# One head-pair's maxima turned and shifted a few stages later, in an attention kernel on one core

## The chip, the cores and the metric

The kernel runs on one core of one Trainium2 chip. The metric is the device time of the whole program in microseconds, the median of repeated runs. TensorE is called PE here, VectorE DVE, ScalarE ACT, GpSimd POOL, and SyncE SP.

## The reference, cut to what matters

The program is a two-layer network on 16 x 256 tokens of width 128 (gated linear attention, a 64-expert layer, causal attention, an 8-expert layer). The change touches the causal attention of the second layer only:

```
k_rope = rotary(c_kv @ W_k_rope);  q_rope = rotary(x @ W_q_rope)
scores = einsum('bqhd,bkhd->bhqk', q, k) + einsum('bqr,bkr->bqk', q_rope, k_rope)[:, None]
scores = where(causal, -inf, scores / sqrt(HD + DR))      # HD 8, DR 32, 16 heads
w = softmax(scores);  attn = einsum('bhqk,bkhd->bqhd', w, v)
```

## The kernel before, in words

The second layer's attention works on 8 groups of 512 tokens (two sequences each) and, within a group, on 8 duos of two heads. A duo is handled in these steps, each a function on its engine:

- SP's `fill` brings queries and keys of the two heads into `S`, a ring of four duos.
- PE's `max_scores` (L1828) computes the scores once, query rows on partitions, in four units (two heads x two sequences), with matmuls L1841 and a mask matmul L1843. DVE's `maxima` reduces each unit (L1306); behind the fourth unit three small operations (L1312, L1314, L1316) write the duo's negated maxima, in two parts, to `ms`.
- PE's `turn_maxima` (L1846) transposes `ms` into 16 rows of bank 7 (L1854). ACT's `shift_rows` (L876) copies them to `mT` (L881) and issues a small DMA (L883) that puts them as two extra rows into the query side of `S`, so that the second scores come out with the maximum subtracted.
- PE's `scores` (L1856) computes the scores again, keys on partitions, in four units n = 0 to 3 (L1867, L1868, for n of 2 and 3 also L1870). The first unit waits for the DMA of the shift row: `pe.wait_ge(s_shift[r], ...)`. ACT's `exponentials` (L887) follow unit by unit in two banks, so unit n waits for exponential n - 2. POOL's `masked` writes zeros over the upper triangle of units 0 and 1; units 2 and 3 have a mask matmul instead.
- PE's `values` (L1873) multiplies with V (L1884, L1888), one duo behind. For every second duo ACT copies the sums (`raw_out`), PE's `turn_values` (L1893) transposes them into bank 7 (L1903), and DVE's `divide` (L1325, L1328) normalizes them.

Bank 7 is shared by `turn_maxima` and `turn_values`. So `turn_values` has a wait for ACT's copy of the maxima turned last:

```
pe.wait_ge(s_raw, n + 1)
pe.wait_ge(s_mT, g * ND + (2 * m + 5 if m < 2 or within(g, NG - 1) else ND))
```

`m` is the pair, with `turned(i)` calling it in slot i for m = (i - 3) // 2 modulo 4. In slot 3 this asks for 5 copies of the group, those of duos 0 to 4; in slots 5, 7 and 1 for those up to duo i + 1.

The order on each engine is written out by hand: a list `slots_of` with one slot for each duo i of a group, repeated for every group, so some 64 slots run one behind another. `next_duo(i, n)` names the duo n ahead, over the group's end if need be. PE's slot i is, in order: `scores` unit 0 of duo i; `max_scores` unit 1 of duo i + 2; in odd slots `turned`; the projections and other stages of the neighbouring groups (`early_on`); `scores` unit 1; `max_scores` unit 2; `values` of duo i - 1; `max_scores` unit 3; `scores` unit 2; further stages (`late_on`); `scores` unit 3; `max_scores` unit 0 of duo i + 3; `turn_maxima` of duo i + 2. ACT's slot is: exponential 0, stages, exponential 1, in even slots `raw_out`, exponential 2, stages, exponential 3, `shift_rows` of duo i + 2. DVE's and SP's lists have the same slots.

Of the kernel before, what the change touches and what calls it, by code (L numbers as in the profile page):

```python
# [122 lines left out]
def steps(stages, leave=0):  # L123

    lags = 1 + max(k for _, k in stages)

    def step(j, p, there):
        for stage, k in stages:
            if there(k):
                stage(Group(j, p, k))  # L130

    for s in range(NG + lags - 1 - leave):
        step(s // 2, s % 2, lambda k: 0 <= s - k < NG)
# [7 lines left out]
def next_duo(i, n):  # L141

    return ((i + n) % ND, NOW if i + n < ND else NOW - 1)
# [7 lines left out]
def build(nc, x, first_w, first_b, w1, b1t, w2, b2, second_w, W1t, W2t, out, const, masks, rope):  # L151
    with ExitStack() as ctx:
# [253 lines left out]
        def at_second(g):  # L406

            return isinstance(g, int) and g == 1
# [310 lines left out]
        def _(act):  # L719
# [116 lines left out]
            def combined_norm(grp):  # L836
                act.wait_ge(s_rs[3], 2 * (grp.g + 1))
                if after(grp.g, 1):
                    act.wait_ge(s_xaTp, grp.g)
                for t in range(GT):  # L840
                    last = act.activation(xa[:, t, :], tile_of(grp.g, t), ACT.Identity, bias=nb[:, 3, t:t + 1], scale=rs[:, 3, t:t + 1])
                last.then_inc(s_xa, 1)
# [17 lines left out]
            def upper(grp, side):  # L860
                if after(grp.g, 1):
                    act.wait_ge(s_parts, 96 * grp.g)
                act.wait_ge((s_q1p, s_kp)[side], grp.g + 1)
                act.activation(qkh[:, side], projection(grp.g, 2 * side)[:], ACT.Copy).then_inc((s_qh, s_kh)[side], 1)
# [11 lines left out]
            def shift_rows(grp, i):  # L876
                g, r = grp.g, i % RD
                act.wait_ge(s_mTp, g * ND + i + 1)
                if after(g, 1) or i >= 2:
                    act.wait_ge(s_shift[(i - 2) % RD], 32 * g + (16 * (1 + (i - 2) // RD) if i >= 2 else 0))  # L880
                act.activation(mT[:, i % 2, :], bank[7][0:16, 0:P], ACT.Copy).then_inc(s_mT, 1)  # L881
                act.wait_ge(s_mT, g * ND + i + 1)
                act.dma_start(SQ[KM:KS, 2 * r:2 * r + 2, :].bitcast(F32), mT[:, i % 2, :]).then_inc(s_shift[r], 16)  # L883

            def exponentials(grp, i, n):
                act.wait_ge(s_st, (grp.g * ND + i) * 4 + n + 1)
                act.activation(PT[:, i % 2, n, :], bank[4 + n % 2][:, P:512], ACT.Exp, scale=SCORE_SCALE).then_inc(s_exp, 1)  # L887
# [13 lines left out]
            def some(i, n):  # L901
                return lambda grp: exponentials(grp, i, n), NOW

            def of_pair(i):
                return lambda grp: raw_out(grp, (i - 1) % ND), NOW if i else NOW + 1

            def shifts(i):
                return lambda grp: shift_rows(grp, i)

            own, late = NOW - 1, NOW + 1  # L910
            early_on = {1: [(lambda grp: upper(grp, 0), own)], 3: [(lambda grp: upper(grp, 1), own)], 4: [(values_in, own), (spread_rope, own)]}
            late_on = {0: [(lambda grp: combined_norm(grp) if at_second(grp.g) else None, own), (norm1_in, own)], 1: [(attended_in, late)],
                       3: [(rope_upper, own)], 5: [(router_in, late)], 7: [(lambda grp: None if at_second(grp.g) else combined_norm(grp), 1)]}
            slots_of = []
            for i in range(ND):
                k, lag = next_duo(i, 2)
                slots_of += [some(i, 0)] + early_on.get(i, []) + [some(i, 1)]
                if i % 2 == 0:
                    slots_of.append(of_pair(i))
                slots_of += [some(i, 2)] + late_on.get(i, []) + [some(i, 3), (shifts(k), lag)]  # L920
            steps(slots_of, leave=1)
            last = Group(NG // 2 - 1, 1, 0)

# [626 lines left out]
        def _(pe):  # L1550
# [397 lines left out]
            def on(i, n, stage, *args):  # L1948
                k, lag = next_duo(i, n)
                return lambda grp: stage(grp, k, *args), lag  # L1950

            def back(i):
                return lambda grp: values(grp, (i - 1) % ND), NOW if i else late

            def turned(i):
                return lambda grp: turn_values(grp, (i - 3) // 2 % (ND // 2)), NOW if i >= 3 else late

            early_on = {1: [(own_q, own)], 2: [(rope_in, own)], 3: [(own_k, own)], 4: [(own_v, own)]}
            late_on = {0: [(norm1_in, own)], 1: [(attended_in, late)], 2: [(output1, late)], 3: [(rope_sum, own)], 5: [(router_in, late)],
                       6: [(logits1, late)], 7: [(earlier1, late)]}  # L1960
            slots_of = []
            for i in range(ND):
                slots_of += [on(i, 0, scores, 0), on(i, 2, max_scores, 1)]
                if i % 2:
                    slots_of.append(turned(i))
                slots_of += early_on.get(i, []) + [on(i, 0, scores, 1), on(i, 2, max_scores, 2), back(i), on(i, 2, max_scores, 3),
                                                   on(i, 0, scores, 2)] + late_on.get(i, [])
                slots_of += [on(i, 0, scores, 3), on(i, 3, max_scores, 0), on(i, 2, turn_maxima)]
            steps(slots_of, leave=1)
            last = Group(NG // 2 - 1, 1, 0)  # L1970

# [119 lines left out]
```

## Time and profile before

| | us |
|---|---|
| median of 3 runs | 884.09 (882.41 to 884.36) |
| profiled execution, own time | 885.39 |
| its span, first to last instruction | 883.2 |
| first and last `turn_maxima` | 354.8 and 720.0 |

All rows below are of the one profiled execution, and their times count from the start of its span. Its own time is 2.19 us above its span. `L1854` is line 1854 of the kernel. In a row of the timeline, the number in brackets is how long the engine was idle before the instruction, and the arrow names what ended that.

### The profile page before, as it was taken

What the parts mean: (1) busy time and instruction counts of PE and PEld (TensorE: products, weight loads), DVE (VectorE), ACT (ScalarE), POOL (GpSimd) and SP (SyncE); (2) the same over time, 40 slices, a digit from 0 to 9 for tenths busy, and PEclk for the clock granted to TensorE, in tenths of its full rate; (3) what the DMA queues carried; (4) which work ended last, traced back from release to release, by engine and by line L of the source; (5) the groups of instructions that cost most, each with busy time, mean ns of one, the idle gap of its engine ahead of it and who ended that gap; (6) DMA issues with size and microseconds to landing.
All of it is one profiled execution on the core that took longest, in us unless ns stands there. A gap on an engine that the chain in (4) does not pass through costs nothing.

```text
span 883.2 us, 19254 instructions
## 1 busy us (share of the span) xinstructions
PE 737.2 (83%) x6185; PEld 511.9 (58%) x6185; DVE 612.1 (69%) x2073; ACT 411.4 (47%) x989; POOL 420.3 (48%) x603
## 2 busy tenths in 40 slices
PE   6888998754999917598989898989899889999980
PEld 2556666532555603466667676777677665666650
DVE  4479998863666634666788887878877765755546
ACT  4356666441221224255555453545555444445544
POOL 2245544343333056753547575662424345676660
PEclk9799999865999968599999998989999998999995
DMA  9999100000799524248674746464545312233219
GB/s 206 347 408 405 62 13 14 13 25 20 271 404 407 229 70 134 63 134 234 221 198 141 206 141 176 135 188 130 174 142 178 102 39 61 80 96 84 75 52 285
DMA packets 83746, 140.53 MB, mean 159 GB/s; under 512 B 11042, under 2 KB 42792, under 8 KB 83398
## 3 DMA queue, kind: packets, MB, share of 16 engines
q1 hardware_dynamic: 74086, 121.96, 43.5%
q0 software_dynamic: 8416, 16.86, 6.6%
q8 instruction: 52, 0.85, 0.4%
q10 hardware_dynamic: 1152, 0.52, 0.2%
q14 instruction: 40, 0.33, 0.1%
HBM read 72.36 MB, written 44.83 MB: 133 GB/s over the span
## 4 chain that ended last, share of the span: by engine, by line
PE 59%; DVE 22%; issue 6%; ACT 4%; DMA 4%; POOL 4%; POOLq 0%; ACTq 0%; SPq 0%; DVEq 0%
PE banks L1982 7%; PE banks L1841 6%; PE banks L1729 4%; PE bank L1747 4%; PE bank L1996 3%; PE bank L1884 3%; POOL sb_R L635 3%; PE bank L1615 3%; DVE sb_mx L1306 3%; PE bank L1867 3%; PE banks L1843 2%; PE bank L1868 2%; DVE sb_st L989 2%; PE bank L1988 2%; DMA sb_S<-sb_mT 1%
## 5 line engine op out<-in xcount | busy, mean ns | idle before, releaser
L1306 DVE TENSOR_REDUCE sb_mx<-banks 128x3 f32<-128x384 f32 x256 | 138.7, 555 | 66.4 <-PE banks L1843 62.3
L887 ACT ACTIVATE sb_PT<-bank 128x384 f32<-128x384 f32 x256 | 120.5, 489 | 126.6 <-PE bank L1870 75.1
L635 POOL DMA_INDIRECT sb_R<-slots_out,sb_gslot x96 | 98.9, 1030 | 84.0 <-ACT sb_PT L887 40.5
L1841 PE MATMUL banks<-sb_S 120*128 120x256 f32 x512 | 120.1, 318 | 16.0 <-DVE sb_mx L1306 13.5
L1867 PE MATMUL bank<-sb_S 122*128 122x256 f32 x256 | 104.5, 409 | 6.6 <-DMA sb_S<-sb_mT 3.8
L1841 PEld LDWEIGHTS banks<-sb_S 120*128 120x128 f32 x512 | 81.9, 199 | 32.9 <-DVE sb_mx L1306 14.9
L672 POOL TENSOR_SCALAR_AFFINE_SELECT sb_PT<-sb_PT 128x256 f32<-128x256 f32 x128 | 52.4, 413 | 96.8 <-ACT sb_PT L887 95.5
L703 POOL DMA_INDIRECT rows_out<-sb_yd,sb_dest x71 | 69.0, 972 | 35.9 <-DVE sb_dest L1511 22.3
L1982 PE MATMUL banks<-sb_w1d,sb_xdT 128*128 x142 | 75.7, 616 | 1.3 <-ACT sb_xdT L926 0.7
L1843 PE MATMUL banks<-sb_maskq,sb_identb 128*128 128x256 bf16 x256 | 75.3, 294 | 0.0
L652 POOL DMA_INDIRECT rows_in<-sb_xg,sb_srow x64 | 63.7, 995 | 22.4 <-issue 19.1
L1868 PE MATMUL bank<-sb_S 122*128 122x256 f32 x256 | 73.3, 286 | 0.0
L1867 PEld LDWEIGHTS bank<-sb_S 122*128 122x128 f32 x256 | 51.3, 201 | 18.8 <-issue 10.4
L1503 DVE TENSOR_TENSOR sb_ac<-banks,sb_sg 128x256 f32<-128x256 f32 x71 | 30.1, 424 | 43.8 <-ACT sb_sg L930 43.8
L820 ACT ACTIVATE sb_gT<-sb_hT 128x512 f32<-128x512 f32 x32 | 20.2, 631 | 81.8 <-DVE sb_hT L1175 81.8
L616 POOL DMA_INDIRECT sb_xs<-xf_rows,sb_sid x32 | 32.1, 1004 | 50.3 <-PE bank L1722 22.4
L930 ACT ACTIVATE sb_sg<-banks 128x256 f32<-128x256 f32 x71 | 27.2, 383 | 60.6 <-PE banks L1982 59.8
L1868 PEld LDWEIGHTS bank<-sb_S 122*128 122x128 f32 x256 | 50.6, 198 | 6.7 <-issue 6.7
L1996 PEld LDWEIGHTS bank<-sb_w2d,sb_acT 128*128 128x128 f32 x284 | 37.5, 192 | 20.7 <-issue 20.6
L570 POOL TENSOR_SCALAR sb_ve<-sb_mv 128x4 f32<-128x4 f32 x24 | 8.4, 352 | 79.5 <-DVE sb_mv L994 78.9
L1615 PEld LDWEIGHTS bank<-sb_Q,sb_K 128*64 128x64 f32 x768 | 29.0, 150 | 28.2 <-DVE sb_K L1064 21.4
L1615 PE MATMUL bank<-sb_Q,sb_K 128*64 128x64 f32 x768 | 36.0, 242 | 11.1 <-DVE sb_K L1064 7.1
(325 smaller groups left out, 1766.3 us busy)
## 6 DMA issues: line engine op xcount, KB each, us to landing
sb_S<-sb_RR SPq DMA_DIRECT2D x56, 384.0 KB
rows_in<-sb_zrow SPq DMA_DIRECT2D x8, 2080.0 KB, 24.4
sb_w1r<-w SPq DMA_DIRECT2D x32, 512.0 KB, 5.9
sb_w2r<-w SPq DMA_DIRECT2D x32, 512.0 KB, 7.7
sb_S<-parts SPq DMA_DIRECT2D x128, 96.0 KB
parts<-sb_qkh SPq DMA_DIRECT2D x32, 256.0 KB
sb_xd<-rows_in SPq DMA_DIRECT2D x71, 65.0 KB
parts<-sb_qkl SPq DMA_DIRECT2D x16, 256.0 KB
```

The costliest lines, as they stand in the source:

```text
L635: pool.indirect_dma_start(out=R[:, grp.par, t * K0 + k, :], out_offset=None, in_=slots_out[:, :], in_offset=bass.IndirectOffsetOnAxis(ap=g ...
L652: pool.indirect_dma_start(out=rows1_in[:, :], out_offset=bass.IndirectOffsetOnAxis(ap=srow1[:, p, t, k:k + 1], axis=0), in_=xg[:, p, t, :] ...
L703: pool.indirect_dma_start(out=rows1_out[:, :], out_offset=bass.IndirectOffsetOnAxis(ap=dest[:, t:t + 1], axis=0), in_=yd[:, t % NQ1, :], i ...
L887: act.activation(PT[:, i % 2, n, :], bank[4 + n % 2][:, P:512], ACT.Exp, scale=SCORE_SCALE).then_inc(s_exp, 1)
L1306: dve.tensor_reduce(m[:, n // GB, n % GB], bank[n % GB][:].rearrange("p (c n) -> p c n", c=4)[:, 1:4, :], AX.X, ALU.max).then_inc(s_maxr, 1)
L1615: last = pe.matmul(bank[6 - lv % 2 if lv else 1][h * HB:(h + 1) * HB, t * HB:(t + 1) * HB], K[:, p, mine], Q[:, p, mine], start=True, stop ...
L1841: pe.matmul(bank[b][:, c * 2 * P:(c + 1) * 2 * P], SQ[0:KM, 2 * r + h, n0:n0 + P], keys, start=(c == 0), stop=False, skip_group_check=True)
L1843: pe.matmul(bank[b][:, P:3 * P], identb[:], maskq[:].rearrange("p a b -> p (a b)"), start=False, stop=True, skip_group_check=True).then_in ...
L1867: pe.matmul(bk[:, 0:2 * P], k1, q, start=True, stop=False, skip_group_check=True)
L1868: last = pe.matmul(bk[:, 2 * P:4 * P], k0, q, start=False, stop=(n < BY_POOL), skip_group_check=True)
L1982: pe.matmul(bank[1 + p][:], xdT[:, p], w1d[:, bass.ds(e, 1), :].rearrange("p o n -> p (o n)"), start=True, stop=True).then_inc(s_h, 1)
L1996: last = pe.matmul(bank[6 + p][:, 0:P], acT[:, p, c * P:(c + 1) * P], w2d[:, bass.ds(e, 1), c, :].rearrange("p o n -> p (o n)"), start=(c ...
```

## The change

Two lists are edited. On PE, `turn_maxima` leaves the end of slot i, where it turned duo i + 2, and stands behind the first `scores` unit and the first `max_scores` unit of the slot, where it turns duo i + 1. On ACT, `shift_rows` leaves the end of the slot likewise and stands behind exponential 0, for duo i + 1. In the running order each of them moves back by two stages on PE and by one on ACT, across the border of a slot. No instruction is added or removed, and the waits inside the functions stay.

```diff
@@ ACT
             for i in range(ND):
-                k, lag = next_duo(i, 2)
-                slots_of += [some(i, 0)] + early_on.get(i, []) + [some(i, 1)]
+                k, lag = next_duo(i, 1)
+                slots_of += [some(i, 0), (shifts(k), lag)] + early_on.get(i, []) + [some(i, 1)]
                 if i % 2 == 0:
                     slots_of.append(of_pair(i))
-                slots_of += [some(i, 2)] + late_on.get(i, []) + [some(i, 3), (shifts(k), lag)]
+                slots_of += [some(i, 2)] + late_on.get(i, []) + [some(i, 3)]
@@ PE
             for i in range(ND):
-                slots_of += [on(i, 0, scores, 0), on(i, 2, max_scores, 1)]
+                slots_of += [on(i, 0, scores, 0), on(i, 2, max_scores, 1), on(i, 1, turn_maxima)]
                 if i % 2:
                     slots_of.append(turned(i))
                 slots_of += early_on.get(i, []) + [on(i, 0, scores, 1), on(i, 2, max_scores, 2), back(i), on(i, 2, max_scores, 3),
                                                    on(i, 0, scores, 2)] + late_on.get(i, [])
-                slots_of += [on(i, 0, scores, 3), on(i, 3, max_scores, 0), on(i, 2, turn_maxima)]
+                slots_of += [on(i, 0, scores, 3), on(i, 3, max_scores, 0)]
```

## Rows read from the trace of the kernel before

**Rows 1.** The page, busy time of each engine, share of the span, instructions

```profile
PE 737.2 (83%) x6185; PEld 511.9 (58%) x6185; DVE 612.1 (69%) x2073; ACT 411.4 (47%) x989; POOL 420.3 (48%) x603
```

**Rows 2.** Stretches: length, busy PE, PEld, DVE, ACT, POOL, granted clock, DMA share, GB/s

```profile
446.00:492.00 46.00, 42.90 (x387) 32.89 (x385) 38.57 (x136) 25.87 (x59) 27.28 (x38) 1.00 0.62 171
543.00:550.00 7.00, 7.00 (x41) 6.30 (x44) 4.27 (x24) 2.23 (x5) 1.43 (x4) 0.55 0.42 117
...
637.00:644.00 7.00, 6.80 (x76) 5.39 (x68) 6.25 (x38) 3.02 (x7) 2.03 (x4) 1.00 0.70 185
```

**Rows 3.** Waits of PE from 330 to 830 us: total, times, longest

```profile
PE bank L1854 <- DVE sb_ms L1316: 13.8, 26, 1.6
...
PE bank L1867 <- DMA sb_S<-sb_mT: 3.8, 4, 1.7
...
PE bank L1867 <- ACT sb_PT L887: 1.8, 10, 0.3
```

**Rows 4.** PE's timeline, slot 2 into slot 3 of group 6: start, length

```profile
660.86 0.28 PE L1843 MATMUL banks<-sb_maskq,sb_identb 128*128 128x256 bf16 x1
660.98 0.27 PE L1854 MATMUL bank<-sb_cst,sb_ms 128*16 128x128 f32 x1
661.01 0.36 PE L1867 MATMUL bank<-sb_S 122*128 122x256 f32 x1
...
661.57 0.28 PE L1843 MATMUL banks<-sb_maskq,sb_identb 128*128 128x256 bf16 x1
661.69 0.60 PE L1903 MATMUL bank<-sb_cst,sb_raw 128*128 128x128 f32 x4
...
665.76 0.68 PE L1867 MATMUL bank<-sb_S 122*128 122x256 f32 x1
```

**Rows 5.** ACT's timeline at the same place

```profile
661.29 0.27 ACT L881 ACTIVATE sb_mT<-bank 16x128 f32<-16x128 f32 x1
661.59 0.62 ACTq L883 DMA_DIRECT2D sb_S<-sb_mT  x1
```

**Rows 6.** PE's timeline, slot 4 into slot 5 of group 6

```profile
671.83 0.28 PE L1843 MATMUL banks<-sb_maskq,sb_identb 128*128 128x256 bf16 x1
672.94 0.28 PE L1854 MATMUL bank<-sb_cst,sb_ms 128*16 128x128 f32 x1 [0.83 <-DVE sb_ms L1316]
...
673.72 0.60 PE L1903 MATMUL bank<-sb_cst,sb_raw 128*128 128x128 f32 x4
```

**Rows 7.** ACT's timeline: an exponential 0 that found ACT idle, and one before slot 4's unit 1

```profile
401.80 1.07 ACT L887 ACTIVATE sb_PT<-bank 128x384 f32<-128x384 f32 x2 [0.70 <-PE bank L1868]
...
668.26 0.49 ACT L887 ACTIVATE sb_PT<-bank 128x384 f32<-128x384 f32 x1
```

**Rows 8.** PE's timeline, first and later scores units: group 0, 5 and 6

```profile
401.26 0.36 PE L1867 MATMUL bank<-sb_S 122*128 122x256 f32 x1 [0.46 <-DMA sb_S<-sb_mT]
...
407.76 0.36 PE L1867 MATMUL bank<-sb_S 122*128 122x256 f32 x1 [0.98 <-DMA sb_S<-sb_mT]
...
600.54 0.28 PE L1854 MATMUL bank<-sb_cst,sb_ms 128*16 128x128 f32 x1 [0.22 <-DVE sb_ms L1316]
...
601.73 0.39 PE L1867 MATMUL bank<-sb_S 122*128 122x256 f32 x1 [0.25 <-ACT sb_PT L887]
...
668.80 0.39 PE L1867 MATMUL bank<-sb_S 122*128 122x256 f32 x1 [0.15 <-ACT sb_PT L887]
...
677.87 0.36 PE L1867 MATMUL bank<-sb_S 122*128 122x256 f32 x1
...
683.44 0.36 PE L1867 MATMUL bank<-sb_S 122*128 122x256 f32 x1
```

**Rows 9.** The chain that ended last: two shift rows from issue to landing

```profile
401.13 6.50 DMA sb_S<-sb_mT
...
418.01 6.75 DMA sb_S<-sb_mT
```

**Rows 10.** ACT's timeline: the shift row issued before slot 6 of group 6

```profile
678.46 0.62 ACTq L883 DMA_DIRECT2D sb_S<-sb_mT  x1
```

## The prediction

> **What bounds the kernel now.** I read the busy times first, then the stretches, then PE's waits in the stretch that the change touches, and last the timelines of PE and ACT slot by slot. Over the whole span PE is busy 83% [rows 1]. In the attention stretch, where every `turn_maxima` lies, it is busier still: 42.9 of 46 us in the stretch from 446 to 492 us, against 38.6 for DVE and 25.9 for ACT [rows 2]. So here PE's queue, in its written order, sets the time: what PE waits is lost, what another engine waits is not. Its waits that the change could touch are three [rows 3]: 13.8 us in 26 waits of `turn_maxima` for DVE's `ms`; 3.8 us in four waits of a duo's first scores for the shift row's DMA; and 1.8 us in ten waits of scores for an exponential.
>
> **What is taken away.** Before, PE stands at the end of a slot until `ms` is there. The normal distance from the mask matmul L1843 to the transpose L1854 is 0.12 us (660.86 to 660.98, [rows 4]). Where PE waits it is longer: 671.83 to 672.94, so 1.11 and a loss of 0.99, 0.16 more than the idle time shown [rows 6]. Behind the change the first scores (0.31 to 0.32 us of PE's queue) and one `max_scores` unit (0.36) go first, 0.68 us in all (661.01 to 661.69, [rows 4]). It looks as if the 13.8 us were to be had. I went through the 26 and find that most are not.
>
> - Eight of them are the long ones: the end of slot 4 in groups 0 to 6 (0.81 to 1.08 us each) and the one behind the last group's slot 0 (the longest of [rows 3]), 8.0 us together. At 672.94 it is one of 0.83 [rows 6]. There `ms` comes so late that the moved transpose meets it at the same time as before: with no wait, slot 5 of group 6 would begin at 671.83 + 0.12 = 671.95 and reach the transpose at 672.63, and `ms` let it go at 672.94. What lay in the wait is filled with 0.68 us of work, but the odd slot behind it then has a new wait (below), which takes it back.
> - Seven are at the end of slot 7 (0.22 us at 600.54, with the 0.16 that the idle time leaves out about 0.38 lost each, [rows 8]). Behind them PE soon waits for ACT, whose last exponential is late: 0.25 us at 601.73 [rows 8]. If PE comes to that place earlier, it waits there longer. I count 0.
> - The rest are small and spread, some 2.5 us in all at places where nothing else stands behind them. These I count as gained: -2.5 us.
>
> **What is added: a wait in the odd slots.** In slots 1, 3, 5 and 7 `turn_values` comes next, and it waits for ACT's copy of the maxima turned last (`s_mT`). Before, the transpose lay 0.71 us ahead of it (660.98 to 661.69, [rows 4]) and the copy was finished at 661.29 + 0.27 = 661.56 [rows 5]: the wait was over when PE came to it. After the change the transpose it waits for is the instruction just ahead. Counted from the start of the slot's first scores:
>
> - the transpose starts at 0.56 + 0.12 = 0.68 (661.57 less 661.01 is 0.56, [rows 4]), and the copy 0.31 later, at 0.99 (660.98 to 661.29, [rows 4, 5]);
> - ACT has exponential 0 ahead of the copy; it starts 0.54 behind its scores (401.26 to 401.80) and takes 0.49, so it ends at 1.03 [rows 5, 7, 8], about when the transpose would let ACT go anyway;
> - the copy takes 0.27 and ends at 1.30; PE starts some 0.05 behind an ACT instruction's end (668.26 + 0.49 = 668.75, scores at 668.80, [rows 7, 8]). So `turn_values` starts at 1.35 where it started at 0.68, and the slot begins 0.03 earlier, as the transpose no longer stands ahead of it. The loss is 0.64 us, with nothing on PE's queue to fill it: it is in order, and what is behind (projection, scores unit 1, `max_scores` unit 2, and DVE's `divide` with the maxima behind that) waits too.
>
> Thirty odd slots have both stages. In 21 of them nothing was late before and the loss is whole: 21 x 0.64 = +13.4 us. In the other nine (slot 5 of the eight groups, slot 1 of the last) the transpose is let go by `ms` at the same time as before or nearly so: copy at 672.94 + 0.31 = 673.25, its end 673.52, `turn_values` at 673.57 instead of 673.72 [rows 6]. That is 0.15 gained each, -1.4 us.
>
> **What is brought nearer its deadline: the shift row.** Its DMA issue came 0.58 us into a slot (661.59 less 661.01, [rows 4, 5]) and comes at about 1.30 after the change. The first scores of the next duo, at the start of the next slot, wait for it, and its transpose now stands behind the first scores of its own slot, so one late row delays the next one's issue. A slot can't be shorter than 1.31 us plus the time from issue to the scores. That time was 6.50 and 6.75 us for two rows on the chain that ended last [rows 9], 0.13 more to PE's start (407.76 less 401.13 is 6.63, [rows 8, 9]), and 4.98 us at 683.44 [rows 8, 10]. Slot 6 of group 0 becomes 1.31 + 6.63 = 7.94 instead of 6.50 us long (401.26 to 407.76): +1.4. Slot 6 of group 6 becomes 6.29 instead of 5.57 (677.87 to 683.44): +0.7. For the two next in line, slot 7 of group 0 and slot 6 of group 1, both when the refills of `S` are under way, I estimate 0.8 each by the same 4.98 us. Elsewhere the slot lasts longer than this needs, or its new wait covers it. Sum: +3.7 us. The bounds are 0, if rows issued 0.7 us later find their way freer, and some 8.5, if they land behind one more refill in slots 6 of all groups (0.7 x 7 more).
>
> In the Trainium skill, page "DMA: Bandwidth & Descriptors", section "Anatomy of one DMA — SWDGE (gpsimd) path", a DMA has a fixed cost of about 2.0 us and this one moves next to nothing. By that rule this term would be nothing, since 1.31 + 2.0 is under every slot's length; the trace shows 6.50 and 6.75 for two of them, and the trace decides.
>
> **What costs nothing.** ACT's copy and issue (0.27 + 0.62 us, [rows 5]) now lie between exponentials 0 and 1 rather than before 0. Exponential 1 then ends at about 1.30 + 0.03 + 0.62 + 0.49 = 2.44 us into a slot, and the unit that waits for it, scores unit 3, starts 4.75 us into slot 3 (661.01 to 665.76, [rows 4]) and about 3 us into the shortest; `max_scores` unit 2, unit 3 and `values` lie in between. Without that cover it would be 0.4 us a slot. POOL's zeros over unit 1 come 0.4 us later and are wanted in the next slot only.
>
> **Sum.** -2.5 + 13.4 - 1.4 + 3.7 = +13.2 us. On the profiled execution 885.39 becomes 898.6; on the median of the runs (1.3 us lower) 884.1 becomes 897.3.
>
> **Rivals.**
>
> - *Only the copy's wait counts, and shift rows land in time.* For it: only four of 64 waited before [rows 3]. Against it: those 6.5 us. 884.1 + 9.5 = 893.6. Chance 0.25.
> - *PE falls to the half clock more often.* In the stretch from 543 to 550 us the granted clock is 0.55 of 2.4 GHz and PE issues 41 matmuls where 637 to 644 has 76 at full clock [rows 2]: such a fall costs about 7 x (1 - 41/76) = 3.2 us. There were two in this stage. The change puts new waits of PE into each group. Two or three more falls give 904 to 907. Two fewer would give 891. By the Trainium skill, "TensorE: Matmul & The Clock Gate", section "HAM oscillation — how this bites in real kernels", idle gaps of PE bring the clock down; its example's gaps are far longer than these 0.64 us, so it speaks for this rival only where a late shift row is added. Chance 0.13.
> - *It is faster: the wait for `ms` goes and the wait for the copy is hidden.* The mechanism would be that ACT's copy is done when PE comes to `turn_values`. It decides when the path from transpose to PE is below some 0.15 us instead of the 0.67 of the rows (0.31 + 0.27 + 0.05 and the copy's place behind exponential 0). Then the whole 13.8 us less the 2.6 that ACT takes back could come: 873. Chance 0.04.
> - *No change.* The new waits take the place of the old ones one for one, as DVE's and ACT's chains would then set the slot's length. DVE is 84% busy in the stretch, so a slot with much on DVE (7, 0) might hide its 0.64. That would need nearly all of them to. 884. Chance 0.04.
> - My forecast, both new waits and the clock about as before: chance 0.54.
>
> **How the numbers follow.** About 0.2% (1.8 us) is what a measurement of this kernel can tell from no change. The forecast and the two rivals slower than before hold 0.54 + 0.25 + 0.13 = 0.92; the chances are 0.04 faster, 0.04 same, 0.92 slower. The range: the lower end is the copy's wait with a few slots hidden by DVE and one fall of the clock fewer (884.1 + 8 - 3 = 889), the upper one the forecast with late rows at their bound (+4.8) and one or two more falls (906). So 889 to 906.
>
> **What the changed kernel's profile would show.** PE's waits for `ms` at L1854 shrink from 13.8 us to a few. L1903 gets a wait for ACT's L881, some 0.5 us each, about 21 to 29 times, 10 to 14 us in total. L1867's wait for the shift row's DMA grows from 3.8 us and four times to about 8 us, mostly in slots 5 to 7. In a quiet group the distance from first scores to `turn_values` in slot 3 is 1.35 instead of 0.68. The first wait of L1867 for an exponential grows at slot 0. I am wrong if L1903 waits for nothing (then the copy is faster than I read it), if the rows' landing times move by more than a microsecond, or if the granted clock of the stretch differs much from before.

## The result and the profile after

| | before | changed |
|---|---|---|
| median, us | 885.45 (10 runs, 879.88 to 891.33) | 896.27 (10 runs, 893.86 to 905.47) |
| profiled execution, own time and span | 885.39 and 883.2 | 895.68 and 893.9 |
| mean granted clock of that execution | 0.917 | 0.925 |
| first scores of 64 slots, first to last | 364.6 | 375.5 |

The change makes the kernel slower: ratio 1.0133, 95% interval 1.0091 to 1.0174. Forecast were 897.3 in 889 to 906, and +13.2 us on the profiled execution; that one is 10.3 us longer, and all of it (10.9) lies in the stage with the 64 slots. The granted clock is no part of the loss: it is a little higher. Between the first and the last first scores PE stood at its lower level for 27.3 us before and for 20.5 after. At the prediction's price of 3.2 us for a fall of this length, the stage would be some 14 us longer at the same clock; this is an estimate.

The page's busy times after the change, which answer to [rows 1]. Every engine has the same instructions and nearly the same work; only the span is longer.

```profile
PE 736.1 (82%) x6185; PEld 505.2 (57%) x6185; DVE 613.3 (69%) x2073; ACT 415.3 (46%) x989; POOL 420.2 (47%) x603
```

The same stretch as the first row of [rows 2]: in 46 us PE now issues 371 matmuls where it issued 387, at full clock in both.

```profile
446.00:492.00 46.00, 41.34 (x371) 31.01 (x369) 36.41 (x130) 24.95 (x56) 24.39 (x35) 1.00 0.56 157
```

PE's waits in the 64 slots and behind them (total, times, longest), which answer to [rows 3]:

```profile
PE banks L1841 <- DVE sb_mx L1306: 16.3, 14, 4.5
PE bank L1903 <- issue: 11.7, 29, 0.4
PE bank L1867 <- DMA sb_S<-sb_mT: 8.7, 7, 2.4
PE bank L1867 <- ACT sb_PT L887: 5.5, 13, 0.9
PE banks L1841 <- DMA sb_S<-parts: 2.7, 1, 2.7
PE bank L1854 <- DVE sb_ms L1316: 1.9, 4, 1.3
PE bank L1903 <- ACT sb_mT L881: 0.4, 1, 0.4
```

Of 13.8 us at L1854, 1.9 are left. In their place stand 12.1 us at L1903, once in each of the 30 odd slots; before it had none of this size. The profile calls 29 of these "issue", that is, it names no releaser; that it is the wait for ACT's copy is read from the two timelines below, and from the kernels further down that move `turn_values`. Here is PE in slot 3 of group 6 (compare [rows 4]):

```profile
668.58 0.36 PE L1867 MATMUL bank<-sb_S 122*128 122x256 f32 x1
...
669.26 0.27 PE L1854 MATMUL bank<-sb_cst,sb_ms 128*16 128x128 f32 x1
669.93 0.63 PE L1903 MATMUL bank<-sb_cst,sb_raw 128*128 128x128 f32 x4 [0.40 <-issue]
```

and ACT at the same place (compare [rows 5]):

```profile
669.57 0.27 ACT L881 ACTIVATE sb_mT<-bank 16x128 f32<-16x128 f32 x1
669.87 0.62 ACTq L883 DMA_DIRECT2D sb_S<-sb_mT  x1
```

The transpose starts 0.68 us behind the slot's first scores, the copy ends at 669.84, and `turn_values` starts 0.09 later, 1.35 behind the first scores. Before, it was 0.68 (661.01 to 661.69). The bracket shows 0.40 of idle PE; the slot loses more, because the idle time is counted only from the end of the transpose, and in [rows 4] the next instruction was issued 0.03 us behind its start.

The slots by their place in a group, as the sum of the distances in us from one slot's first scores to the next one's, over all groups:

| slot | 0 | 1 | 2 | 3 | 4 | 5 | 6 | 7 | sum |
|---|---|---|---|---|---|---|---|---|---|
| before | 50.3 | 45.8 | 42.7 | 46.5 | 47.9 | 42.9 | 50.4 | 38.0 | 364.6 |
| changed | 50.2 | 51.0 | 42.9 | 50.4 | 40.3 | 49.0 | 54.7 | 37.0 | 375.5 |
| difference | -0.1 | +5.2 | +0.2 | +3.9 | -7.6 | +6.1 | +4.3 | -1.0 | +10.9 |

Three things are to be seen. Slots 1 and 3 are longer by 0.60 and 0.59 us in each quiet group (5.47 to 6.07, 5.90 to 6.49). Slot 4 gives up its long waits for `ms`, and slot 5 takes most of it back. Slot 6 grows.

**Slots 4 to 6.** The chain that ended last, before the change, from the transpose of slot 4 in group 3 to `max_scores` unit 2 in slot 6 (start, length, what):

```profile
532.67 0.28 PE bank L1854
...
537.70 0.43 DVE sb_ms L1316
538.13 1.06 DVE sb_X L1264 x4
...
539.54 0.67 DVE sb_st L989 x3
540.24 0.57 DVE sb_mx L1306
...
540.94 0.47 PE banks L1841 x2
```

and the same chain after it:

```profile
540.67 0.28 PE bank L1854
540.94 0.40 issue
541.35 0.63 PE bank L1903 x4
...
545.71 0.43 DVE sb_ms L1316
546.14 1.06 DVE sb_X L1264 x4
...
547.55 0.67 DVE sb_st L989 x3
548.25 0.57 DVE sb_mx L1306
...
548.95 0.47 PE banks L1841 x2
```

From transpose to `max_scores` it is 8.27 us before and 8.28 after, in group 2 it is 8.16 and 8.15. Two of the kernels below, which have `turn_values` later and hardly wait for the copy, show 8.27 and 8.28 in group 3 as well. So in these two groups neither PE's order nor the copy's wait matters behind the transpose: DVE's maxima, its `ms` and four operations of the projections (L1264) have to be done before PE may go on in slot 6. In group 4 the distance grew from 7.72 to 8.44, in group 5 from 7.54 to 7.71. PE's wait in slot 6 is 2.14, 2.23 and 2.11 us in groups 2 to 4, where it was 1.48, 1.57 and 1.56; in group 5 it is shorter, 1.22 after 1.53.

**Slot 7 into slot 0.** PE behind slot 7 of group 5:

```profile
652.53 0.27 PE L1854 MATMUL bank<-sb_cst,sb_ms 128*16 128x128 f32 x1
653.49 0.38 PE L1867 MATMUL bank<-sb_S 122*128 122x256 f32 x1 [0.69 <-ACT sb_PT L887]
```

Slots 7 and 0 of that group together grow from 10.13 to 10.30 us, by 0.17 and not by 0.64. The wait at L1903 is there as well (0.40 at 648.06). But before the change PE waited for DVE twice in that slot, here at L1943:

```profile
643.85 0.19 PE L1943 MATMUL banks<-sb_M1b,sb_tri 128*128 128x32 bf16 x1 [0.20 <-DVEq L1381]
```

and again for 0.22 us at the transpose behind it (as at 600.54 in [rows 8], a group earlier). Both waits are gone now. The other groups whose slots 7 and 0 ran at full clock in both kernels differ by +0.61 (group 0), -0.04 (group 1) and +0.30 us (group 2).

**Shift rows.** The latest row of group 6, in its slot 6, on ACT and on PE (compare [rows 10] and 683.44 in [rows 8]):

```profile
687.60 0.62 ACTq L883 DMA_DIRECT2D sb_S<-sb_mT  x1
```

```profile
693.01 0.36 PE L1867 MATMUL bank<-sb_S 122*128 122x256 f32 x1 [1.81 <-DMA sb_S<-sb_mT]
```

From issue to the scores it is 5.41 us, where before it was 4.98. The row's DMA landed 5.28 us behind its issue. Where no refill shares its way, a row lands much sooner: the one issued at 669.87 above took 1.95 us, and 33 of the 64 rows took under 2.1.

### The profile page after: what moved, and what is told of

It is laid out like the page before. It is cut to its first block, busy times and chain, and to the rows that moved or that the text cites. A ratio compares the mean times of both kernels' runs of the same rounds, so it can differ in the third digit from the quotient of the medians.

```text
span 893.9 us, 19254 instructions
## 1 busy us (share of the span) xinstructions
PE 736.1 (82%) x6185; PEld 505.2 (57%) x6185; DVE 613.3 (69%) x2073; ACT 415.3 (46%) x989; POOL 420.2 (47%) x603
## 4 chain that ended last, share of the span: by engine, by line
PE 57%; DVE 20%; issue 7%; DMA 6%; ACT 4%; POOL 4%; SPq 1%; POOLq 0%; DVEq 0%; ACTq 0%
PE banks L1841 6%; PE banks L1982 5%; PE banks L1729 4%; DMA sb_S<-sb_mT 4%; PE bank L1747 4%; PE bank L1884 3%; POOL sb_R L635 3%; PE bank L1615 3%; PE bank L1996 3%; PE bank L1867 3%; PE banks L1843 2%; DVE sb_mx L1306 2%; PE bank L1868 2%; PE bank L1903 2%; DVE sb_st L989 2%
## 5 line engine op out<-in xcount | busy, mean ns | idle before, releaser
L1867 PE MATMUL bank<-sb_S 122*128 122x256 f32 x256 | 103.7, 405 | 14.3 <-DMA sb_S<-sb_mT 8.7
L1982 PE MATMUL banks<-sb_w1d,sb_xdT 128*128 x142 | 73.7, 600 | 1.6 <-issue 0.9
L1867 PEld LDWEIGHTS bank<-sb_S 122*128 122x128 f32 x256 | 50.8, 198 | 26.9 <-ACT sb_PT L887 13.7
L930 ACT ACTIVATE sb_sg<-banks 128x256 f32<-128x256 f32 x71 | 27.3, 385 | 61.1 <-PE banks L1982 61.1
```

What stands on the lines that cost most here:

```text
L1867: pe.matmul(bk[:, 0:2 * P], k1, q, start=True, stop=False, skip_group_check=True)
L1982: pe.matmul(bank[1 + p][:], xdT[:, p], w1d[:, bass.ds(e, 1), :].rearrange("p o n -> p (o n)"), start=True, stop=True).then_inc(s_h, 1)
```

## The experiments

Each median stands beside runs of the kernel before on the same chip (ratio, 95% interval). The chips were three: the kernel before had a median of 885.29 us beside the first four experiments, 886.09 beside the small refills and the first two with a busy PE, and 884.20 beside all others. So kernels of different sets are compared by their ratios, not by their microseconds. The page of each has its waits in the same form; where an edit adds a line, L1903 is called L1904 and so on.

**Odd slots alone.** `turn_maxima` and `shift_rows` move only where i is odd.

```diff
+                moved = i % 2 == 1
+                slots_of += [on(i, 0, scores, 0), on(i, 2, max_scores, 1)] + ([on(i, 1, turn_maxima)] if moved else [])
...
+                slots_of += [on(i, 0, scores, 3), on(i, 3, max_scores, 0)] + ([on(i, 2, turn_maxima)] if moved else [])
```

> The transpose and the shift row are moved in odd slots only (duos 0, 2, 4, 6); the rows of duos 1, 3, 5, 7 stay at the slot's end. Theory (three terms: copy waits in the odd slots, late shift rows mostly in slot 6, waits for the maxima removed): all copy waits stay (about 12 us of PE's idle time at L1903, 30 times), the waits for the maxima behind slot 4 stay removed, the late rows of duo 7 in slot 6 go back to their old lead, so L1867's waits for the shift row's DMA fall from 8.7 to about 5 us. Total 890 to 893. Rival (the late shift rows are nothing, all of the loss is the copy's wait): 896, as the changed kernel. Rival (the loss comes from moving the row in any slot alike): 891 as half of the change, and half the waits at L1903.

896.47 us in 6 runs (888.85 to 905.9), ratio 1.0111 (1.0072 to 1.0150). The runs lie far apart, at granted clocks from 0.923 down to 0.906. The expected 890 to 893 was too low for this median; that of the four shortest runs is 893.6. Its waits:

```profile
PE bank L1904 <- issue: 11.7, 29, 0.4
PE bank L1855 <- DVE sb_ms L1317: 4.9, 15, 1.6
PE bank L1868 <- DMA sb_S<-sb_mT: 3.3, 4, 1.4
```

The copy's wait is whole and the shift rows wait no more than before. So most of the loss can be had without the later rows of the other duos.

**Even slots alone.** The same with i even: no `turn_values` is in these slots.

```diff
+                moved = i % 2 == 0
```

> The transpose and the shift row are moved in even slots only (duos 1, 3, 5, 7). Theory: no copy wait at L1903 at all (under 1 us), the waits for the maxima behind slots 5 and 7 go, the long ones behind slot 4 (8 us) come back, slot 6 stays longer than before by late rows of duo 7. Slot 6 costs 3 to 4 us, the removed waits give back 1 to 2: total 885 to 889, against 885.5 before. Rival (only the copy wait costs): 883 to 885. Rival (the loss is in moving the row in any slot alike): 891.

890.22 us in 12 runs, ratio 1.0045 (1.0020 to 1.0071), 1 us above what was expected. L1904 waits for nothing, the waits for `ms` are 11.3 us, and the rows wait as in the changed kernel:

```profile
PE bank L1868 <- DMA sb_S<-sb_mT: 9.3, 7, 2.5
```

The two halves (+1.1% and +0.45%) add up to 1.6%, the whole is 1.3%; the intervals do not tell these apart.

**The change, with `turn_values` later.** In odd slots it stands behind the projections and scores unit 1, so that the copy is done when PE comes to it.

```diff
+                slots_of += early_on.get(i, []) + [on(i, 0, scores, 1)]
                 if i % 2:
                     slots_of.append(turned(i))
-                slots_of += early_on.get(i, []) + [on(i, 0, scores, 1), on(i, 2, max_scores, 2), back(i), on(i, 2, max_scores, 3),
+                slots_of += [on(i, 2, max_scores, 2), back(i), on(i, 2, max_scores, 3),
```

> The changed kernel, with turn_values moved behind the projections and scores unit 1 of its odd slot, so that PE has 0.4 to 1 us of other work while ACT copies. Theory: L1903's wait falls from 12.1 us to under 2 us, slots 1 and 3 fall from 6.07 and 6.49 us back to about 5.5 and 5.9; late shift rows stay (slot 6 about 6.5 to 7). Total 886 to 890. Rival (the copy wait only stands where another wait would, DVE's or the shift row's): the time stays at 893 or more although L1903 no longer waits.

894.43 us in 6 runs, ratio 1.0096 (1.0065 to 1.0128): missed by more than 4 us. The edit did what it should, 12.1 us at L1903 became

```profile
PE bank L1903 <- issue: 1.9, 12, 0.2
```

and slots 1 and 3 went back to 5.49 and 5.92 us. But the 64 slots took 375.7 us together, as much as in the changed kernel; slots 6 and 7 were longer. Three stretches behind the wait of slot 6 in groups 2, 3 and 4 (length, busy PE, PEld, DVE, ACT, POOL, granted clock, DMA share, GB/s) show why:

```profile
503.00:510.00 7.00, 7.00 (x33) 6.26 (x34) 3.78 (x24) 2.75 (x6) 1.65 (x3) 0.53 0.52 139
551.00:558.00 7.00, 7.00 (x42) 5.84 (x34) 4.23 (x27) 2.34 (x5) 1.65 (x3) 0.51 0.42 108
599.00:606.00 7.00, 7.00 (x43) 5.65 (x37) 4.04 (x26) 2.07 (x4) 2.64 (x5) 0.50 0.40 113
```

The granted clock is at its lower level. From 380 us to the last first scores 34 us ran so, against 10 in the changed kernel's profile. Whether the copy's wait is worth its 12 us could not be read from this pair.

**Odd slots alone, with `turn_values` later.** Both edits together.

> Both: moved in odd slots only, and turn_values behind scores unit 1. Theory: neither copy waits nor late rows of duo 7 remain, and the 8 us of waits behind slot 4 are covered by work, though slot 5 then ends at the time at which duo 6's shift row lands, so only 2 to 4 us of them are kept: total 880 to 884, the fastest of these. Rival (the waits for the maxima were worth nothing, since something else takes their place in slot 5): 885 to 886, as before.

885.70 us in 12 runs, ratio 0.9998 (0.9970 to 1.0025), 2 us above what was expected. Against the odd slots alone, the order of `turn_values` is the only difference: 1.0111 against 0.9998, some 10 us (8 by the medians, if of the odd slots alone the four shortest runs are taken). But it is not faster than before: its slot 4 gives up 8.7 us in sum, and its slot 5 takes 10.2.

**The copy's wait alone.** Everything stays as before, but `turn_values` stands right behind the `turn_maxima` of the even slot ahead.

```diff
-                if i % 2:
-                    slots_of.append(turned(i))
...
                 slots_of += [on(i, 0, scores, 3), on(i, 3, max_scores, 0), on(i, 2, turn_maxima)]
+                if i % 2 == 0:
+                    slots_of.append(turned(i + 1))
```

> The kernel before with nothing moved but turn_values: from its place in the odd slot to the end of the even slot before it, right behind turn_maxima, so that it waits for ACT's copy, while shift row and transpose keep their places. Theory: L1903 waits some 0.4 us about 30 times, slots that end in an even number get 0.6 us longer where nothing else was late, the shift row's waits stay at 3.8 us: 8 to 12 us above the kernel before, 894 to 898. Rival (the changed kernel's loss is mostly late rows or the clock): 886 to 890.

898.74 us in 6 runs, ratio 1.0155 (1.0113 to 1.0198), 1 us above the expected 894 to 898, the 64 slots 376.2 us. PE's waits, and below them its timeline at the end of an even slot:

```profile
PE bank L1854 <- DVE sb_ms L1316: 13.9, 25, 2.1
PE bank L1903 <- issue: 11.7, 29, 0.4
...
PE bank L1867 <- DMA sb_S<-sb_mT: 0.9, 1, 0.9
```

```profile
669.13 0.27 PE L1854 MATMUL bank<-sb_cst,sb_ms 128*16 128x128 f32 x1
669.81 0.63 PE L1903 MATMUL bank<-sb_cst,sb_raw 128*128 128x128 f32 x4 [0.40 <-issue]
```

The waits for `ms` are as before, those for shift rows less than before, and the kernel is as slow as the changed one or slower. A `turn_values` that stands right behind a `turn_maxima` is enough for a loss of this size. The two kernels do not lose it in the same slots: here all waits for `ms` stand as well, slots 2 and 3 grow by 4.2 us in sum, slots 6 and 7 by 5.0, and 4 and 5 by 1.3. So it shows what this wait can cost, and not how the changed kernel's loss is made up.

**Small refills, before and changed.** To take away what the shift rows share their way with, the refill of `S` with the rotated keys moves one partition instead of 96. This leaves out most of those rows of `S`, so the scores are computed from old data, with the same instructions.

```diff
-                    sp.dma_start(S[0:KR, :, 2 * r + h, :].bitcast(F32), RR[:].bitcast(F32)).then_inc(s_fill[h][r], 16)
+                    sp.dma_start(S[0:1, :, 2 * r + h, :].bitcast(F32), RR[0:1].bitcast(F32)).then_inc(s_fill[h][r], 16)
```

> The kernel before, but SP's refill of the rope rows of S (56 DMAs of 384 KB) copies one partition instead of 96: this leaves out most of that refill, so the output is not the reference's. All waits and their counts stay. Theory: the shift rows waited behind these refills, so L1867's wait for the shift row's DMA (3.8 us, 4 times) falls to under 1 us: total about 881 to 884. Rival (rows are late for another reason, their own queue or their number of packets): the waits stay.

> The changed kernel with the same small refill (same part left out). Theory: its 8.7 us of waits for the shift row's DMA fall to under 1 us too, the copy's waits (12 us, 30 times) stay, and the distance between this one and the kernel before with small refills is what the copy's wait alone is worth: 6 to 8 us instead of about 11. Total 888 to 891. Rival (late rows are worth nothing, other waits take their place): the distance stays at 11.

Before with small refills: 883.51 us (12 runs), as expected, ratio 0.9963 (0.9936 to 0.9990). Changed with small refills: 893.57 (12 runs), ratio 1.0072 (1.0039 to 1.0105). The waits for shift rows fell, in the changed kernel from 8.7 to

```profile
PE banks L1841 <- DVE sb_mx L1306: 18.2, 13, 4.2
...
PE banks L1841 <- DMA sb_S<-parts: 4.5, 1, 4.5
PE bank L1867 <- DMA sb_S<-sb_mT: 2.8, 2, 1.9
```

but the waits of `max_scores` grew from 19.0 to 22.7, and the distance between the two kernels stayed: 10.1 us, or 1.1% where it was 1.3%. The expected 888 to 891 was missed, and the rival (other waits take their place) is what came. The refills are what makes nearly all late rows late: in the changed kernel the row issued in slot 6 of group 6 now lands 2.19 us behind its issue, where it took 5.28, and of the 63 rows whose landing this trace shows one took over 4 us (6.84, in slot 1 of group 1). With late rows out of the way slot 6 has the same length in both kernels, to 0.01 us, in groups 0, 1, 5 and 6. But over all groups it is still 4.0 us longer in the changed one, in groups 2 to 4 and 7 (in groups 3 and 4 both kernels have a fall of the clock there). So the late rows are real as waits, but slot 6 grows nearly as much without them, and that they cost the kernel 3.7 us is not shown.

**A busy PE in slot 6.** In the profiles of both kernels, from 380 us on, the granted clock falls about at the end of a PE wait of 1.5 to 2.2 us, or within 2 us behind it, and most often this is the wait in slot 6. So six matmuls without use, into a bank that is free there, stand ahead of `max_scores` unit 2 of slot 6 in groups 2 to 5.

```diff
+            def busy(grp):
+                if grp.g in (2, 3, 4, 5):
+                    pe.wait_ge(s_v1, grp.g + 2)
+                    for _ in range(6):
+                        pe.matmul(bank[2].rearrange("p (t n) -> p t n", t=GT), ones[:], ones[:].unsqueeze(1).broadcast_to([P, GT, P]),
+                                  start=True, stop=True)
```

It was put into five of the kernels: first into the change with `turn_values` later, then into the kernel before, the changed one, the odd slots with `turn_values` later, and the copy's wait alone.

> The changed kernel with turn_values behind scores unit 1, and six bf16 matmuls of 512 columns into an unused bank (1.3 us at the full clock) in slot 6 of groups 2 to 5, just ahead of the place where PE waits 1.2 to 2.2 us for DVE's maxima. Theory: turn_values later gained little (894.4) because PE's clock fell behind this wait in 5 places of the profile; with PE busy there the clock falls in slot 6 and 7 go, the mean granted clock rises from 0.912 to 0.92 or more, total 887 to 890. Rival (the clock is not driven by this wait): falls as often, time 894 to 896.

> The kernel before with the same six matmuls in slot 6 of groups 2 to 5. Theory: its two falls of the clock in the attention stage (behind waits of 1.57 us in groups 3 and 4) go: 879 to 883. Rival (not driven by this wait): 885 to 887.

> The changed kernel as it is, with the six matmuls in slot 6 of groups 2 to 5. The question is what the change costs with the clock out of play: the kernel before with them took 878.0. Theory (copy waits of 0.6 us in slots 1 and 3, some 0.2 in slot 7, late shift rows): 10 to 12 us above that, 888 to 890, and about 10 us above the kernel that has turn_values later as well (885.5) minus what the clock gave, so at least 3 above it. Rival (the change costs mainly through the clock): 881 to 884.

> Moved in odd slots only, turn_values behind scores unit 1, and the six matmuls. Theory: the best of what is left of the change; the waits for the maxima behind slot 4 turn into the wait of slot 6 for DVE's chain, so it gains nothing over the kernel before with the same matmuls (878.0): 877 to 881. Rival (the removed waits are real gain once the clock holds): 872 to 875.

> The same with the six matmuls in slot 6 of groups 2 to 5. Theory: the distance to 878.0 (the kernel before with them) is the copy wait alone without the clock: 7 to 11 us, 885 to 889, so most of the distance of the changed kernel with them. Rival: under 4 us.

| kernel | without, ratio to before | granted clock | with a busy PE: us, ratio | granted clock |
|---|---|---|---|---|
| before | 1 | 0.917 | 878.02, 0.9891 (0.9849 to 0.9933) | 0.9245 |
| changed | 1.0133 | 0.920 | 891.46, 1.0085 (1.0053 to 1.0116) | 0.925 |
| changed, `turn_values` later | 1.0096 | 0.912 | 885.52, 0.9981 (0.9953 to 1.0009) | 0.926 |
| odd slots, `turn_values` later | 0.9998 | 0.920 | 881.85, 0.9967 (0.9946 to 0.9988) | 0.9255 |
| copy's wait alone | 1.0155 | 0.917 | 897.12, 1.0127 (1.0088 to 1.0167) | 0.918 |

The clocks are medians over the runs, without a busy PE for before of its profiled execution; the medians of its runs in the three sets are 0.917, 0.915 and 0.917. The third and the first row with a busy PE were measured on one chip, the other three on another. In the kernel before, the six matmuls lie in the wait (PE in slot 6 of group 3):

```profile
541.43 1.47 PE L1962 MATMUL banks<-sb_ones 128*128 128x512 bf16 x6
543.16 0.47 PE L1841 MATMUL banks<-sb_S 120*128 120x256 f32 x2 [0.27 <-DVE sb_mx L1306]
```

and the stretch behind the same place of the third kernel, whose clock stood at 0.51 to 0.53 above, now reads

```profile
500.00:507.00 7.00, 6.40 (x65) 4.36 (x63) 5.29 (x22) 4.39 (x11) 1.93 (x4) 1.00 0.69 199
548.00:555.00 7.00, 6.71 (x59) 5.02 (x58) 5.48 (x19) 5.75 (x15) 3.83 (x5) 1.00 0.52 142
```

By the ratios, two kernels gained clearly: the one before (1.1%) and the one with `turn_values` later (1.0096 to 0.9981). For the changed kernel (0.5%), the odd slots and the copy's wait alone (0.3% each) the two intervals overlap, so a gain is not shown. It settles the miss with `turn_values` later: with both at about the same granted clock, its ratio is 0.9981 and the changed kernel's 1.0085, some 9 us apart. The changed kernel stays above the one before, 1.0085 against 0.9891. These are 17 us by the ratios, and 13.4 by the medians of the two chips (891.46 less 878.02), so its loss is not the clock's. The kernel before with a busy PE, at 878.0 us, is the fastest of all and beats both kernels of the case. The first four came within 2 us of what was expected, on one side or the other. The last one missed it by 8 us: its clock did not rise, and its falls of the clock came elsewhere, at 703, 731 and 744 us of its profile. Why, no run tells.

## Why the prediction was right, and where its sum was not

- **Which waits of `ms` are lost and not had: right.** 13.8 us fell to 1.9, and the 64 slots became longer. Slot 4 gave up 7.6 us in sum and slot 5 took 6.1 of them. Together they became 1.5 us shorter, where -1.4 was forecast, but this agreement is luck: the forecast had 0.15 less in each group, and by groups 0 to 7 it was +0.20, +0.25, -0.67, -0.69, +0.16, +0.52, +0.29 and -1.62. What groups 2 and 3 saved came back as a longer wait in slot 6, which the forecast did not see, since DVE's chain sets the distance from slot 4's transpose to there.
- **The small waits counted as gain.** What is left of 13.8 us without the long ones and those of slot 7 is 4.3 us, not 2.5, and one of these waits is long: 1.64 us at 720.02, of which 1.31 is left after the change (at 731.38). That 2.5 us were gained is not to be seen in the slots where such waits stood and no `turn_values` does: slots 0 and 2 are as long as before (-0.1 and +0.2 us).
- **The wait for the copy: right in place and size.** Forecast were 1.35 us from first scores to `turn_values`, and 1.35 is what the row shows; 0.64 of loss a slot, and 0.60 and 0.59 were measured in slots 1 and 3; 10 to 14 us at L1903, and 12.1 were there. The kernel before with `turn_values` alone moved into this wait is as slow as the changed one (1.0155 against 1.0133), and taking it away from the kernel with the odd slots alone gives back all (1.0111 to 0.9998).
- **The count of 21 was too high.** The seven slots 7 were counted at 0.64 and showed 0.17 where looked at, in the group shown above. The step that failed is the statement that nothing was late there: DVE was, by 0.2 us and 0.2 us again, and PE's new wait took the place of these. At 0.17 the term would be 14 x 0.60 + 7 x 0.17 = 9.6 us, not 13.4. The three other groups that can be compared (+0.61, -0.04, +0.30) do not change this much.
- **Exponentials at slot 0:** the wait of L1867 for ACT was forecast to grow there; it went from 1.8 to 5.5 us, and 4.4 of these are at slot 0 of groups 1 to 6. That it would eat what slot 7 gains was right.
- **Late rows: right as waits, mostly luck as a sum, open as a cost.** L1867's wait for the DMA went from 3.8 us and four times to 8.7 and seven (about 8 forecast), and slot 6 grew by 4.3 us in sum. But the largest part of the term failed: slot 6 of group 0 was to go from 6.50 to 7.94 us and took 6.39. Its row landed after 4.97 us, not after the 6.50 that the sum carried over from the row before the change. The other three parts measured +1.1 (slot 6 of group 6, 0.7 forecast), +0.3 and +1.2 (slot 7 of group 0 and slot 6 of group 1, 0.8 each). The even slots alone, which have late rows and no copy's wait, lose 0.45%, about 4 us. But with small refills these waits fell by 5.9 us, and the changed kernel's ratio fell by 0.6% where that of the one before fell by 0.4%. What holds PE in slots 6 of groups 2 to 4 is then something else, DVE by the chain above. By the Trainium skill, page "DMA: Bandwidth & Descriptors", section "Anatomy of one DMA — SWDGE (gpsimd) path", a DMA of that path has a fixed cost of about 2.0 us. The shift rows are issued by ACT and not by GpSimd. For rows that nothing disturbs the trace agrees (1.95 us for the one at 669.87); for a row beside a refill it does not (5.28 us to landing for the one at 687.60), and the prediction took its prices from such rows.
- **The sum.** It was +13.2, and the profiled execution has +10.3, the median of the runs +10.8 (896.27 less 885.45), or +12.2 against the 884.09 of the first runs. So the number was met, and the terms in part by luck. Too much was counted for slots 7 (some 3 us) and for the late row in group 0 (1.5 us); nothing was counted for slots 6 in groups 2 to 4 and 7 (+2.4 us in sum), and nothing for the clock, which stood at its lower level for 6.8 us less and so hid some 3 us.
- **What the terms are worth with the clock held.** Taking the copy's wait out is worth 10 us where only the odd slots are moved, but only some 3 us (1.0133 to 1.0096) in the whole change. With a busy PE it is 9 us there too (1.0085 to 0.9981), so most of this difference was the clock's. The rest of the loss is 7.5 us with a busy PE (885.52 less 878.02, on one chip) and has to do with what is later in all slots. The forecast had 13.4 for the first part, and for all the rest together about nothing (-2.5 - 1.4 + 3.7). The second is the step that was too small; how it shares between late rows, ACT and DVE stays open.
- **The rival with the half clock fell** for this change: 0.925 against 0.917 in the profiled executions, and 0.920 against 0.917 or less as the medians of the runs. It was the right rival for another kernel, the one with `turn_values` later. The rivals of a faster kernel and of no change fell with the ratio.

## What to carry to other kernels

Where two stages share a bank, an engine that works in its written order wants work between them, at least as long as the other engine's path through it (here transpose, copy, hand-over: 0.67 us); moving the first stage next to the second makes a wait in each round that no trace of before shows. Before counting a wait as gain, follow the chain of the other engine to the next place where the same queue waits for it: 11.9 us of waits went here and the stage still grew. And test with a kernel that has only the suspected wait, and look at the granted clock before believing that taking a wait away was worth nothing.

## What the runs showed of the hardware

In these profiles PE's granted clock fell behind single waits of 1.5 to 2.2 us in a stage where PE was otherwise 90% busy. In the kernel before, PE waits 1.57 us ahead of 540.94, and then:

```profile
541.00:548.00 7.00, 7.00 (x46) 5.91 (x47) 4.27 (x27) 1.84 (x4) 1.65 (x4) 0.61 0.53 138
```

In the changed kernel a longer wait in the same place (2.23 us at 548.95) was followed by full clock, in the group before (2.14 us at 500.50) by 0.76 over seven microseconds:

```profile
499.00:506.00 7.00, 5.50 (x42) 4.15 (x43) 4.76 (x26) 2.02 (x4) 3.14 (x6) 0.76 0.65 172
```

So such a wait does not always bring it down, and when it does the stretch is not always the same. What the runs show on the other side: 24 matmuls without use, 1.47 us of PE in each of four groups and inside waits that were there anyway, made the kernel before 1.1% faster (ratio 0.9891) and the one with `turn_values` later 1.2% (1.0096 to 0.9981). For the other three kernels no gain clear of noise is shown.

A shift row of 8 KB landed 1.9 to 2.1 us behind its issue in 33 of 64 cases, and 4.1 to 7.3 us behind it in eleven, of which ten were issued in slots 5 and 6. In the changed kernel with refills of one partition instead of 96, it was over 4 us for one of the 63 rows whose landing the trace shows.
